# Own order for the last two sequences, a second bank for the last adapter, and five routing groups

## The chip, the cores and the metric

The kernel runs on one core of one Trainium2 chip. The metric is the device time of one execution in microseconds. Engines are named as in the profile: PE (TensorE), DVE (VectorE), ACT (ScalarE), POOL (GpSimd), SP (the DMA-issuing queue).

## What is computed

Eight sequences of 256 tokens, 256 wide, go through two layers. The reference, cut to its core:

```python
x = x + _L0_ffn_ref(_L0_cond_ref(x, ids0, ...))   # layer 0
x = x + _L1_ffn_ref(_L1_cond_ref(x, ids1, ...))   # layer 1
# cond: an adapter per sequence: norm(x + relu(x @ W1[id] + b1) @ W2[id] + b2) * gamma[id] + beta[id]
# L0_ffn: ternary up projection of rounded tokens, depthwise conv of 3 taps, silu,
#         rounding again per token, ternary down projection
# L1_ffn: 16 experts; per token
scores = sigmoid(x @ router.T); choice = scores + bias
# two best of four expert groups (by the sum of each group's two best), four best experts in them,
# weights normalised; out = sum over these of weight * (silu(x @ gate) * (x @ up)) @ down
```

## The kernel before

A sequence is two tiles of 128 tokens. Layer 0 and the adapter and router of layer 1 run as a software pipeline over the sequences: on PE a loop over i issues, for several sequences at once, the stages of the layer-0 adapter (`adapter0_*`), the up projection (`up_pair`), the last conv pair (`conv_pair`), the transposes to tokens (`hidden_by_token`), the transposes back (`quant_by_channel`), the down projection (`ffn_out`), the layer-1 adapter (`adapter1_in`, `_hidden`, `_out`), the transposes of its normalised output (`normed_by_width`) and the router (`logits`). ACT and DVE have loops with the matching stages: on ACT rounding, silu, copies out of PSUM; on DVE the scaling (`hidden_scales`), the residual (`hidden_residual`), statistics and norm (`adapter1_stats`, `adapter1_norm`), and `keep_logits`. Each engine runs its list strictly in the written order and waits on semaphores, so an instruction that waits holds all behind it. The last two turns of the loop hold only the tails of sequences 6 and 7.

Routing is done in groups of sequences (`ROUTE`, L48): `scores` on ACT (sigmoid), then on DVE `group_sums`, `group_ranks`, `top_experts`, `choices`, `weights`; `places` on PE counts the tokens ahead, and `destinations` on DVE gives each token and expert its slot in a DRAM table. POOL's `send` writes the rows there, four indirect DMAs for a tile, in eight row buffers. The first two groups (sequences 0 to 4) are early: from their counts the `list_*` steps on DVE make a list of 24 full expert tiles, so that the expert stage can start while the rest is routed. SP waits for that list (`s_table`) and for the early sends, then loads expert tiles.

The expert stage has 79 tiles of 128 rows, each for one expert: PE transposes the rows (`x_by_width`, L804), gate and up (L813), a transpose (L826), down (L835); ACT copies and takes silu, DVE multiplies and copies. `steps` issues them, and `normed_by_width` and `logits` of the last sequence, and its routing, are put between the first tiles. A last stage sums four terms for each token.

PSUM is cut by hand into eight banks: `p_pair` (two), `p_tok` (four), `p_a` and `p_c` (one each). The layer-1 adapter uses `p_c` for every sequence; `p_a` is the layer-0 adapter's. `keep_clock(bank, n)` issues n matmuls of ones into a bank that nobody reads. Two rounds of 16 stand in the last two turns (L773 to L776), and 6 and 20 around `places(2)` in `start_experts` (L838).

## Time and profile before

| | |
|---|---|
| median of 3 runs | 371.77 us (370.08 to 372.74) |
| the profiled execution | 372.92 us, span 371.0 us |
| busy in the span: PE, DVE, ACT, POOL | 332.7, 271.6, 206.6, 177.0 us |
| mean granted PE clock | 0.954 |
| chain that ended last: PE, DVE, issue, ACT | 57%, 30%, 6%, 5% |

The busy share is an average over stages with different limits: up to about 190 us the two layers' pipeline, then a hand-over, and from about 217 us the expert tiles, which PE fills. A PE instruction of fp32 data shows as two entries for each matmul. A group or timeline entry is given by line; one line of a helper (L901 is every ACT copy) can serve several stages, told apart by the tiles named.

### The profile page before, as it was taken

The numbers are of one execution on the slowest core, as the hardware profiler recorded it, in microseconds if no ns is written. First come the engines' busy times: TensorE is split into PE (matmuls) and PEld (weight loads), VectorE is DVE, ScalarE is ACT, GpSimd is POOL, SyncE is SP. The second block draws the span as 40 slices with busy tenths as digits, with TensorE's granted clock in tenths as the row PEclk, the third lists the DMA queues.
The fourth block names the chain that finished last, engine by engine and source line by source line (L and its number), as shares of the span: only waits on it lengthen the run. The fifth ranks groups of instructions, "written<-read, shape, count | busy, mean of one in ns | idle before, by whom it ended". The sixth has DMA issues, their size and how long they took to land.

```text
span 371.0 us, 7466 instructions
## 1 busy us (share of the span) xinstructions
PE 332.7 (90%) x1916; PEld 253.5 (68%) x1916; DVE 271.6 (73%) x887; ACT 206.6 (56%) x421; POOL 177.0 (48%) x220
## 2 busy tenths in 40 slices
PE   8975888999997959979599898999999999999994
PEld 3542666878785748766476466878888888888841
DVE  0489799999999999999674936784355555555596
ACT  1458587778889835996245347555534334343301
POOL 3610002212121027787635577577777777656540
PEclk9989899999999886999779998999999999999999
DMA  6624337826573006264271295698765553679796
GB/s 216 202 74 96 113 92 247 258 83 189 161 267 73 0 0 126 82 127 138 66 137 43 93 269 169 197 234 259 230 196 150 162 157 125 195 213 367 261 337 226
DMA packets 56119, 61.53 MB, mean 166 GB/s; under 512 B 10754, under 2 KB 51213, under 8 KB 56080
## 3 DMA queue, kind: packets, MB, share of 16 engines
q1 hardware_dynamic: 47440, 41.83, 41.4%
q0 software_dynamic: 6864, 16.86, 12.6%
q10 hardware_dynamic: 1776, 2.38, 1.9%
q8 instruction: 17, 0.28, 0.3%
q14 instruction: 22, 0.18, 0.2%
HBM read 39.85 MB, written 23.15 MB: 170 GB/s over the span
## 4 chain that ended last, share of the span: by engine, by line
PE 57%; DVE 30%; issue 6%; ACT 5%; POOL 1%; DVEq 0%; ACTq 0%; POOLq 0%
PE p_tok L813 18%; PE p_tok L835 9%; PE p_pair L804 5%; DVE cb L1196 4%; PE p_tok L564 3%; PE p_pair L564 2%; DVE cb L1201 2%; DVE gb L1185 2%; DVE q L1210 2%; PE p_c L686 2%; PE p_tok L651 2%; DVE ya L1149 2%; PE p_tok L666 2%; DVE ya L1145 2%; PE p_c L700 1%
## 5 line engine op out<-in xcount | busy, mean ns | idle before, releaser
L813 PE MATMUL p_tok<-gate_up,x1T 128*128 x316 | 82.4, 384 | 0.3 <-ACT x1T L901 0.3
L519 POOL DMA_INDIRECT sent<-rows,dest x64 | 63.9, 998 | 25.2 <-issue 18.0
L1419 DVE SCALAR_TENSOR_TENSOR ya<-zk,act,p_tok 128x128 f32<-128x128 f32 x79 | 27.4, 347 | 55.4 <-ACT zk L1026 54.5
L813 PEld LDWEIGHTS p_tok<-gate_up,x1T 128*128 128x128 f32 x316 | 54.6, 193 | 4.8 <-issue 0.6
L901 ACT ACTIVATE x1T<-p_pair 128x256 f32<-128x256 f32 x79 | 30.1, 383 | 34.6 <-PE p_pair L804 34.6
L835 PE MATMUL p_tok<-down,za 128*128 x158 | 48.4, 388 | 0.0
L1026 ACT ACTIVATE zk<-p_tok 128x128 f32<-128x128 f32 x79 | 22.0, 278 | 35.3 <-PE p_tok L813 34.8
L551 POOL DMA_INDIRECT done<-zb,home x31 | 30.9, 997 | 11.0 <-issue 5.8
L804 PE MATMUL p_pair<-ident,act 128*128 128x128 f32 x158 | 30.3, 275 | 0.0
L835 PEld LDWEIGHTS p_tok<-down,za 128*128 128x128 f32 x158 | 24.1, 192 | 6.9 <-issue 1.1
L498 POOL TENSOR_SCALAR rstd_c<-mv_c 128x2 f32<-128x2 f32 x8 | 2.6, 322 | 55.0 <-DVE mv_c L1140 55.0
L804 PEld LDWEIGHTS p_pair<-ident,act 128*128 128x128 f32 x158 | 22.3, 143 | 7.8 <-issue 0.2
L920 ACT ACTIVATE cb<-gb,convs 128x256 f32<-128x256 f32 x48 | 26.1, 593 | 2.1 <-DVE gb L1185 1.6
L1196 DVE SCALAR_TENSOR_TENSOR cb<-gb,convs,cb 128x256 f32<-128x256 f32 x48 | 23.1, 522 | 0.5 <-ACT cb L920 0.5
L498 POOL TENSOR_SCALAR rstd_a<-mv_a 128x2 f32<-128x2 f32 x8 | 2.6, 330 | 43.5 <-DVE mv_a L1140 43.5
L636 PE MATMUL p_pair<-gb,diag 128*128 128x256 f32 x96 | 22.8, 387 | 0.0
L1185 DVE TENSOR_TENSOR gb<-p_pair,deq_bc 128x512 f32<-128x512 f32 x32 | 22.0, 687 | 0.5 <-PE p_pair L625 0.5
L1201 DVE SCALAR_TENSOR_TENSOR cb<-gb,convs,cb 128x256 f32<-128x256 f32 x48 | 22.4, 507 | 0.0
L625 PE MATMUL p_pair<-qT,ternary 128*128 128x256 bf16 x128 | 21.2, 295 | 1.0 <-ACT act L937 0.9
L940 ACT ACTIVATE act<-cb 128x512 f32<-128x512 f32 x24 | 15.0, 626 | 11.7 <-DVE cb L1201 11.6
L1210 DVE TENSOR_REDUCE q<-p_tok 128x1 f32<-128x1024 f32 x16 | 19.4, 1215 | 1.7 <-PE p_tok L651 1.6
L636 PEld LDWEIGHTS p_pair<-gb,diag 128*128 128x128 f32 x96 | 18.1, 194 | 2.4
(256 smaller groups left out, 747.1 us busy)
## 6 DMA issues: line engine op xcount, KB each, us to landing
act<-sent SPq DMA_DIRECT2D x79, 129.0 KB, 2.5
gate_up<-in_gate_upT SPq DMA_DIRECT2D x4, 1024.0 KB, 6.8
rows<-done SPq DMA_DIRECT2D x8, 512.0 KB, 6.8
sent<-pad SPq DMA_DIRECT2D x17, 129.0 KB
ga<-in_l_gamma SPq DMA_DIRECT2D x16, 128.0 KB, 3.1
be<-in_l_beta SPq DMA_DIRECT2D x16, 128.0 KB, 4.4
down<-in_downT SPq DMA_DIRECT2D x4, 512.0 KB, 8.0
xTb<-in_xT SPq DMA_DIRECT2D x7, 256.0 KB, 3.2
```

Of the source, the lines that this page charges most:

```text
L519: pool.indirect_dma_start(out=sent[:, :], in_=rows[:, t % RT, c, :], in_offset=None, out_offset=bass.IndirectOffsetOnAxis(ap=dest[:, t, c: ...
L551: pool.indirect_dma_start(out=done[:, :], in_=yr[n % YR], in_offset=None, out_offset=bass.IndirectOffsetOnAxis(ap=home[:, n % YR:n % YR + ...
L636: ins = pe.matmul(p_pair[m % 2][:, c * S:(c + 1) * S], diag[:, PE_PAIRS.index(p), c, k, :], gb[m % 2][:, c, k:k + S], start=k == 0, stop=k ...
L804: ins = pe.transpose(p_pair[n % 2][:, k * P:(k + 1) * P], xr[n % XR][:, k * P:(k + 1) * P], ident[:])
L813: ins = pe.matmul(p_tok[:, n % 2 * 512:n % 2 * 512 + 2 * HI], xTe[n % 2][:, k, :], gate_up[:, bass.ds(e, 1), k, :], start=k == 0, stop=k = ...
L835: pe.matmul(y_place(n), hTe[n % 2], down[:, bass.ds(e, 1), :], start=True, stop=True).then_inc(e_y, 1)
L901: return act.activation(o, i_, ACT.Copy)
L1185: dve.tensor_tensor(gb[m % 2][:, :, 1:S + 1], p_pair[m % 2][:, :].rearrange("p (c t) -> p c t", c=2), deq_bc[b % 2][:].rearrange("p (a t) ...
L1196: marks.append(mark(dve.scalar_tensor_tensor(cb[m % 2][:, c, :], gb[m % 2][:, c, 0:S], convs[:, ch, 0:1], cb[m % 2][:, c, :], ALU.mult, AL ...
L1201: ins = dve.scalar_tensor_tensor(cb[m % 2][:, c, :], gb[m % 2][:, c, 2:S + 2], convs[:, ch, 2:3], cb[m % 2][:, c, :], ALU.mult, ALU.add)
L1210: link(dve.tensor_reduce(q[:, 0, :], p_tok[:, j * F:(j + 1) * F], AX_X, ALU.max, apply_absolute_value=True))
L1419: dve.scalar_tensor_tensor(he[n % 2], sg[n % 2], xr[n % XR][:, D + 1:D + 2], p_tok[:, n % 2 * 512 + HI:n % 2 * 512 + 2 * HI], ALU.mult, AL ...
```

## The change

On all engines the last two turns of the loops are replaced by a list written out for sequences 6 and 7. In PE's list the down projection of sequence 6 stands ahead of the transposes of sequence 5's norm, 28 fillers stand behind `places(1)`, and the last adapter's first steps (`adapter1_in(7)`, `adapter1_hidden(7)`) ahead of sequence 6's logits. To allow that, the layer-1 adapter of sequence 7 uses `p_a` (`p_ad1`). The routing group of sequences 5 and 6 is split in two, so there are five groups; `places` of the two middle groups goes to `p_pair[1]` (`places_bank`), with a wait for `destinations(3)` ahead of the second expert tile's transposes, which use that bank. DVE makes the early list later, behind `destinations(2)`. POOL sends in a matching order. The fillers around `places` in `start_experts` are 14 and 6. The last group's indices in the tile steps go from 3 to 4 (not shown).

```diff
-    ROUTE = [(0, 3), (3, 5), (5, 7), (7, 8)]
+    ROUTE = [(0, 3), (3, 5), (5, 6), (6, 7), (7, 8)]
             return p_c if b == 1 else p_a
+
+        def p_ad1(b):
+            return p_a if b == NB - 1 else p_c
+
+        def places_bank(h):
+            if h < EARLY_GROUPS - 1:
+                return p_tok
+            return p_pair[1] if EARLY_GROUPS <= h < len(ROUTE) - 1 else p_a
-            send(1, 0)
-            send(1, 1)
+            for k in range(3):
+                send(1, k)
             rstd(NB - 2, mv_c, rstd_c, s_mvc, s_rsc)
-            send(1, 2)
             send(1, 3)
+            send(2, 0)
             rstd(NB - 1, mv_c, rstd_c, s_mvc, s_rsc)
-            for k in range(4):
-                send(2, k)
+            send(2, 1)
             for k in range(2):
                 send(3, k)
+            for k in range(2):
+                send(4, k)
             def adapter1_in(b):
                 pe.wait_ge(s_x1, TB * (b + 1))
-                if b:
+                if b == 0:
+                    pe.wait_ge(s_deq, 2)
+                elif b < NB - 1:
                     pe.wait_ge(s_lg, b)
                 else:
-                    pe.wait_ge(s_deq, 2)
+                    pe.wait_ge(s_deq, NB)
+                    pe.wait_ge(s_dest, EARLY_GROUPS)
                 for k in range(DK):
                     for j in range(TB):
-                        ins = pe.transpose(p_c[:, k * S + j * P:k * S + (j + 1) * P],
+                        ins = pe.transpose(p_ad1(b)[:, k * S + j * P:k * S + (j + 1) * P],
...
             def normed_by_width(b):
                 pe.wait_ge(s_xf, b + 1)
+                if b == NB - 1:
+                    pe.wait_ge(s_lg, b)
+                out_ = places_bank(h)
                 if h < EARLY_GROUPS - 1:
-                    out_ = p_tok
                     pe.wait_ge(s_x1, TB * p_tok_use["sequence"] + 1)
                     p_tok_use["places"] = h + 1
+                elif h < EARLY_GROUPS:
+                    pe.wait_ge(s_deq, NB)
+                elif h < len(ROUTE) - 1:
+                    pe.wait_ge(s_silu, NP * NB)
+                    pe.wait_ge(s_dest, h)
                 else:
-                    out_ = p_a
-                    pe.wait_ge(s_deq, NB)
-                    pe.wait_ge(s_dest, h)
+                    pe.wait_ge(s_xf, NB)
-            for i in range(3, NB + 4):
+            for i in range(3, NB + 2):
...
-                if i == NB + 2:
-                    keep_clock(p_pair[0][:, :], 16)
-                if i == NB + 3:
-                    keep_clock(p_pair[0][:, :], 16)
...
+            ffn_out(NB - 2, 0)
+            quant_by_channel(NB - 2, 1)
+            conv_pair(NB - 1, 3)
+            ffn_out(NB - 2, 1)
+            places(1)
+            keep_clock(p_pair[0][:, :], 28)
+            hidden_by_token(NB - 1, 0)
+            normed_by_width(NB - 3)
+            hidden_by_token(NB - 1, 1)
+            logits(NB - 3)
+            quant_by_channel(NB - 1, 0)
+            adapter1_in(NB - 2)
+            quant_by_channel(NB - 1, 1)
+            adapter1_hidden(NB - 2)
+            ffn_out(NB - 1, 0)
+            adapter1_out(NB - 2)
+            ffn_out(NB - 1, 1)
+            adapter1_in(NB - 1)
+            adapter1_hidden(NB - 1)
+            places(2)
+            normed_by_width(NB - 2)
+            logits(NB - 2)
+            adapter1_out(NB - 1)
...
+                if n == 1:
+                    pe.wait_ge(s_dest, len(ROUTE) - 1)
...
                 experts(0)
+                keep_clock(p_pair[0][:, :], 14)
+                places(3)
                 keep_clock(p_pair[0][:, :], 6)
-                places(2)
-                keep_clock(p_pair[0][:, :], 20)
...
-            for i in range(2, NB + 3):
+            for i in range(2, NB + 1):
...
+            conv_centre(NB - 1, 2)
+            hidden_integers(NB - 2, 0)
+            hidden_round(NB - 2, 1)
+            hidden_factor(NB - 2, 1)
+            normed_rows(NB - 4, 0)
+            normed_rows(NB - 4, 1)
+            silu(NB - 1, 1)
+            hidden_integers(NB - 2, 1)
+            silu(NB - 1, 2)
+            silu(NB - 1, 3)
+            normed_by_width(NB - 3)
+            hidden_round(NB - 1, 0)
+            hidden_factor(NB - 1, 0)
+            hidden_round(NB - 1, 1)
+            adapter1_x(NB - 2)
+            hidden_factor(NB - 1, 1)
+            hidden_integers(NB - 1, 0)
+            adapter1_relu(NB - 2)
+            scores(2)
+            hidden_integers(NB - 1, 1)
+            normed_rows(NB - 3, 0)
+            normed_rows(NB - 3, 1)
+            adapter1_x(NB - 1)
+            adapter1_relu(NB - 1)
+            normed_by_width(NB - 2)
+            scores(3)
...
-                places = p_tok if h < EARLY_GROUPS - 1 else p_a
+                places = places_bank(h)
...
-                if i - 5 == ROUTE[EARLY_GROUPS - 1][1] - 1:
-                    destinations(EARLY_GROUPS - 1)
-                if i == ROUTE[EARLY_GROUPS - 1][1] + 5:
-                    list_sizes(False)
-                    list_passed(False)
-                    list_experts(False)
-                    list_jumps(False)
-                    list_rows(False)
-                    list_taken()
...
-            choose(2)
+            dequant_pair(NB - 1, 3)
+            choose(1)
+            destinations(1)
+            adapter1_stats(NB - 3)
+            conv_sides(NB - 1, 2)
+            hidden_residual(NB - 2, 0)
+            adapter1_norm(NB - 3)
+            hidden_residual(NB - 2, 1)
+            hidden_scales(NB - 1, 0)
+            hidden_scales(NB - 1, 1)
+            keep_logits(NB - 3)
+            group_sums(2)
+            group_ranks(2)
+            top_experts(2)
+            choices(2)
+            hidden_residual(NB - 1, 0)
+            adapter1_stats(NB - 2)
+            weights(2)
+            hidden_residual(NB - 1, 1)
+            adapter1_norm(NB - 2)
+            destinations(2)
+            list_sizes(False)
+            list_passed(False)
+            list_experts(False)
+            list_jumps(False)
+            list_rows(False)
+            keep_logits(NB - 2)
+            list_taken()
+            group_sums(3)
             adapter1_stats(NB - 1)
-            destinations(2)
+            group_ranks(3)
+            top_experts(3)
+            choices(3)
+            weights(3)
+            destinations(3)
             adapter1_norm(NB - 1)
             steps(0, 2)
...
```

## Rows read from the trace of the kernel before

**Rows 1.** Chain that ended last, in time order: start, length, engine, line; expert tiles.
```profile
237.35 0.87 PE p_tok L813 x4
238.98 0.86 PE p_tok L813 x4
```

**Rows 2.** Windows: stretch, length, busy (count) of PE, PEld, DVE, ACT, POOL; clock; DMA.
```profile
177.00:180.00 3.00, 0.54 (x3) 0.04 (x1) 2.97 (x11) 0.43 (x1) 1.66 (x3) 1.00 0.12 44
180.00:183.00 3.00, 1.32 (x6) 1.15 (x7) 1.59 (x4) 1.09 (x4) 2.39 (x3) 0.57 0.27 91
...
189.00:192.00 3.00, 2.31 (x11) 1.65 (x9) 2.63 (x12) 1.59 (x3) 0.65 (x1) 0.73 0.99 114
182.00:211.00 29.00, 26.62 (x140) 18.91 (x139) 17.73 (x72) 13.08 (x18) 14.68 (x17) 0.85 0.38 93
```

**Rows 3.** Timeline, 155 to 186: start, length, engine, line, out<-in; idle before.
```profile
160.75 1.28 ACT L1014 ACT_TABLE_LOAD   x1
162.05 0.26 ACT L1014 ACTIVATE score<-lg 128x64 f32<-128x64 f32 x1
173.93 3.61 PE L564 MATMUL p_pair<-ones_b 128*128 128x512 bf16 x16
180.10 0.82 ACT L937 ACTIVATE act<-p_pair,convs 128x256 f32<-128x256 f32 x2
180.75 0.88 DVE L1149 SCALAR_TENSOR_TENSOR xf<-yk,rstd_c,be 128x256 f32<-128x256 f32 x2
181.68 1.12 PE L708 MATMUL p_c<-ident,xf 128*128 128x128 f32 x4 [4.14 <-DVE xf L1149]
184.30 1.73 PE L717 MATMUL p_c<-router,xfT 128*128 128x16 f32 x8
184.54 0.48 DVE L1217 SCALAR_TENSOR_TENSOR xs<-p_tok,q,xs 128x256 f32<-128x256 f32 x1 [2.92 <-PE p_tok L666]
```

**Rows 4.** Groups by line: instructions, busy us and mean ns, idle before.
```profile
L519 POOL DMA_INDIRECT sent<-rows,dest x64 | 63.9, 998 | 25.2 <-issue 18.0 <-DVE dest L1348 7.2
L666 PE MATMUL p_tok<-ternary,q2T 128*128 128x256 bf16 x128 | 18.3, 291 | 0.0
L976 ACT ACTIVATE zb<-p_tok,q 128x1024 f32<-128x1024 f32 x16 | 17.8, 1110 | 0.8 <-DVE q L1155 0.5
L901 ACT ACTIVATE x1T<-p_c 128x512 f32<-128x512 f32 x8 | 4.7, 590 | 7.5 <-PE p_c L678 7.5
```

**Rows 5.** Timeline, 186 to 212, second-layer adapter of sequence 6.
```profile
191.06 1.13 PE L686 MATMUL p_c<-x1T,wdn 128*128 128x256 f32 x4 [0.69 <-ACT x1T L901]
196.48 0.76 DVE L1137 BATCH_NORM_STATS2 bn_c<-p_c 128x6 f32<-128x256 f32 x2 [1.23 <-PE p_c L700]
```

**Rows 6.** Windows of single steps; the last four: two-tile routing and its sum.
```profile
187.85:189.46 1.61, 1.61 (x9) 1.61 (x8) 1.54 (x3) 0.00 (x0) 1.30 (x2) 0.50 0.98 55
206.74:210.38 3.64, 3.64 (x13) 2.05 (x14) 3.39 (x20) 1.84 (x2) 1.84 (x2) 1.00 0.30 109
191.08:195.25 4.17, 4.10 (x21) 2.55 (x22) 3.79 (x17) 4.11 (x7) 0.00 (x0) 1.00 0.44 109
168.03:173.33 5.30, 4.61 (x31) 3.58 (x30) 4.82 (x31) 4.79 (x7) 4.08 (x5) 1.00 0.41 147
...
224.78:225.77 0.99, 0.65 (x4) 0.22 (x2) 0.88 (x6) 0.99 (x1) 0.69 (x2) 1.00 0.74 271
...
233.48:235.16 1.68, 1.68 (x33) 1.41 (x32) 1.50 (x11) 0.92 (x3) 0.45 (x1) 1.00 0.44 93
235.59:236.92 1.33, 1.33 (x9) 1.13 (x8) 1.23 (x9) 0.66 (x2) 0.00 (x0) 1.00 0.27 28
sum 7.19, PE 6.63 PEld 5.09 DVE 6.53 ACT 4.46 POOL 3.45; mean PE 1.10 PEld 0.85 DVE 1.09 ACT 0.74 POOL 0.57
```

**Rows 7.** Timeline, from 214: last norm on DVE, its transposes on PE.
```profile
214.45 0.88 DVE L1149 SCALAR_TENSOR_TENSOR xf<-yk,rstd_c,be 128x256 f32<-128x256 f32 x2
218.12 0.60 PE L708 MATMUL p_c<-ident,xf 128*128 128x128 f32 x4
```

More of the change, by code:

```diff
@@ L685, in adapter1_hidden @@
                 for k in range(DK):
-                    ins = pe.matmul(p_c[:, 0:S], wdn[b % 2][:, k, :], x1T[:, k, :], start=k == 0, stop=k == DK - 1)
+                    ins = pe.matmul(p_ad1(b)[:, 0:S], wdn[b % 2][:, k, :], x1T[:, k, :], start=k == 0, stop=k == DK - 1)
                 ins.then_inc(s_zk, 1)
@@ L881, in _ @@
             steps(3, 8)
-            places(3)
+            places(4)
             steps(8, TILES + 2)
@@ L991, in adapter1_x @@
                 act.wait_ge(s_x1T, b + 1)
-                copy(x1T[:].rearrange("p k t -> p (k t)"), p_c[:, :]).then_inc(s_x1Te, 1)
+                copy(x1T[:].rearrange("p k t -> p (k t)"), p_ad1(b)[:, :]).then_inc(s_x1Te, 1)
             def adapter1_relu(b):
                 act.wait_ge(s_zk, b + 1)
-                act.activation(zk[:], p_c[:, 0:S], ACT.Relu, bias=bdn[b % 2][:, 0:1]).then_inc(s_zr, 1)
+                act.activation(zk[:], p_ad1(b)[:, 0:S], ACT.Relu, bias=bdn[b % 2][:, 0:1]).then_inc(s_zr, 1)
             def normed_by_width(b):
@@ L1090, in _ @@
             x_copy(4)
-            scores(3)
+            scores(4)
             gate(3)
@@ L1223, in adapter1_stats @@
                     dve.wait_ge(s_rsc, b)
-                stats(p_c, bn_c, mv_c, s_mvc)
+                stats(p_ad1(b), bn_c, mv_c, s_mvc)
             def adapter1_norm(b):
@@ L1230, in adapter1_norm @@
                     dve.wait_ge(s_rows, TB * b)
-                norm(p_c, yk, xf, mv_c, rstd_c, ga1[b % 2], be1[b % 2]).then_inc(s_xf, 1)
+                norm(p_ad1(b), yk, xf, mv_c, rstd_c, ga1[b % 2], be1[b % 2]).then_inc(s_xf, 1)
             def keep_logits(b):
@@ L1458, in _ @@
             weight_clip(1, w2f)
-            for i in range(2, NB + 3):
+            for i in range(2, NB + 1):
                 run(dequant_pair, i - 2, 3)
@@ L1495, in _ @@
             steps(2, 3)
-            group_sums(3)
+            group_sums(4)
             steps(3, 4)
-            group_ranks(3)
+            group_ranks(4)
             steps(4, 5)
-            top_experts(3)
+            top_experts(4)
             steps(5, 6)
-            choices(3)
+            choices(4)
             steps(6, 7)
-            weights(3)
+            weights(4)
             steps(7, 8)
-            destinations(3)
+            destinations(4)
             steps(8, 10)
```

8 lines of the change are left out of this document (4 added, 4 removed).

## The prediction

> **What bounds the kernel now.** I read the chain that ended last first. From tile 8 on it is one repeated step of the expert stage: a gate-and-up matmul group every 1.63 us [rows 1], PE without a pause to the end. The diff touches nothing there, so I ask only when that stage starts. Before it lies the hand-over from layer 0 to layer 1, 182 to 211 us, and there no engine is full: the windows view has DVE busy 17.73 of 29 us, and PE's granted clock at 0.85 on average [rows 2]. This is the stretch that the change reorders.
>
> The clock comes next. PE ends its 16 fillers at 173.93 + 3.61 = 177.54, waits 4.14 us for the first normalised rows of sequence 5, and starts again at 181.68 [rows 3]. The three-microsecond windows show the clock at 1.00, then 0.57, and 0.73 in the one from 189 [rows 2]. It has two levels, 2.4 GHz and half of that; 0.57 means 2.6 of 3 us at half, 0.73 means 1.6, so it was down from about 180.4 to 190.6. The four transposes at 181.68 took 1.12 us [rows 3], the same four at 218.12 took 0.60 [rows 7]: a price of 1.87 times.
>
> What opens the expert stage is the normalisation of the last sequence. Its DVE norm ends at 214.45 + 0.88 = 215.33, and PE's `normed_by_width(7)` runs at 218.12 [rows 7], behind 20 fillers and the first tile. I follow that one instruction through the new order: all of the tile work behind it keeps its order, so the shift of this start is the shift of the end.
>
> **Part 1: the earlier half of the new order gains.** Up to PE's last convolution the issued order is the same as before. Then `ffn_out(6,1)` goes ahead of the wait for sequence 5, so its residual on DVE, before at 184.54 behind an idle wait of 2.92 us [rows 3], comes right behind the norm of sequence 5 (180.75 + 0.88 = 181.63 [rows 3]), and ends at 182.1. The 28 fillers cost 28 x 3.61/16 = 6.3 us [rows 3], from about 174.5 to 180.9; they stand in time in which PE waited anyway, since the last silu ends only at 180.10 + 0.82 = 180.92 [rows 3]. So they cost nothing and the clock stays up. The transposes of sequence 7 then run 181.0 to 182.1 and the first channel maximum starts at 182.1 in place of 187.85 [rows 6]: 5.7 us won there.
>
> **Part 2: the split group eats it.** Each maximum with its scale takes 1.61 us (187.85 to 189.46) [rows 6], so the second scale is ready at 185.4. ACT rounds to 186.5 (1.11), copies sequence 6's transposes to 187.1 (0.59) [rows 4], PE's down projection takes 1.13 [rows 5] to 188.35, a relu half as wide as that copy (0.5 taken) reaches 188.9. Only then stands `scores(2)`: table load and sigmoid, 160.75 to 162.05 + 0.26 in the trace, 1.56 us [rows 3], to 190.4. DVE, free since 185.6, waits these 4.8 us in `group_sums(2)`, and behind it are queued both residuals of sequence 7 and the statistics of sequence 6.
>
> What the routing of a two-tile group costs stands in the trace as the old last group: six stretches, from sums to destinations, 7.19 us, the first 0.99, the last (row copies, positions, destinations) 1.33, the weights 1.68 [rows 6]. Sums to choices is thus 7.19 - 1.33 - 1.68 = 4.18. The four-tile group took 5.30 for the same part [rows 6]: twice the tokens, 1.27 times the time, so two groups cost some 5 us of DVE more than one over all parts. From 190.4: choices done at 194.6; one residual 0.48 [rows 3]; statistics 1.05 (0.76 and the small aggregates) [rows 5] to 196.1; weights 1.68; second residual to R = 198.2.
>
> At one place a page of the Trainium skill speaks against the change. ScalarE: Activation LUTs, section "What ACT_TABLE_LOAD costs", gives 1283 ns for the load and about 1380 ns more for a drain. The trace has load to sigmoid in 1.30 us, with nothing between [rows 3]. With the page's drain R would be about 199.6 and the end 1.4 us later; I go by the rows.
>
> **Part 3: PE idles without fillers.** PE's up projection with bias rows takes 3.64 us (206.74 to 210.38) [rows 6] and an `ffn_out` 18.3/16 = 1.14 us at most, 1.0 where the clock is up (estimate) [rows 4]. ACT's integers are ready as the relu starts, so `ffn_out(7,0)` ends at 189.5, the up projection of sequence 6 at 193.1, `ffn_out(7,1)` at 194.1. The next instruction, `adapter1_in(7)`, waits for the residual at R = 198.2: 4.1 us of idle PE, as long as the gap that put the clock down before [rows 3], and no `keep_clock` stands in it. That gap lowered it about 2.9 us after its start for about 10.2 us; the same here gives half speed from about 197 to 207.2.
>
> **Part 4: the last adapter, own bank or not.** The other bank lets `adapter1_in(7)` run before sequence 6's logits. From R, at half speed: transposes 1.12 [rows 3], copy 0.6 [rows 4], down projection 1.13 x 1.87 = 2.1, `places(2)` 0.5 (estimate; a dozen 16- to 32-column matmuls), transposes of sequence 6 1.12, copy 0.6, logits 1.73 [rows 3], six hand-overs of 0.05: 8.05, to 206.25. Then the up projection: the 0.95 us until the clock is back do about 0.5 us of full-speed work, and the remaining 3.1 end it at S = 210.3. With the clock up throughout, the same terms are 0.60 + 0.6 + 1.13 + 0.5 + 0.6 + 0.6 + 0.93 + 0.3 + 3.64 = 8.9: S = 207.1. With half speed throughout, 8.05 + 1.87 x 3.64 = 14.9: S = 213.1.
>
> DVE's own path to S: `destinations(2)` waits for `places(2)` until 202.7 (201.2 at full clock), 1.0 more, then the early lists and the taken counts 4.17 [rows 6], a 32-column logits copy 0.2 (estimate), sums 0.99 [rows 6]: 209.1, or 207.6. So S is PE's 210.3, or at full clock DVE's 207.6. These lists were off the path before, in DVE's waits; `scores(3)` needs no second table load, as no silu lies between.
>
> From S on DVE is unbroken: statistics 1.05, ranks to choices 4.18 - 0.99 = 3.2, weights 1.68, destinations 1.33: D = S + 7.2 = 217.5. `places(3)` fits under the weights. Then the norm, 2 x 0.88 [rows 7], and `normed_by_width(7)` at D + 1.83 = 219.3. Against 218.12 [rows 7] that is 1.2 us later. The new wait of `x_by_width(1)` for group 3's destinations also ends at D, and PE's queue behind it (first gate-and-up) is through by D + 1.55, so it adds nothing.
>
> **Edits costed at nothing.** Sends on POOL: one costs about 1.28 us (998 ns and 0.3 of issue) [rows 4], so 12 in a row from 179.5 end at 194.7, before the statistics of sequence 6 at 196.1; the fourth tile's four end at 202.5. If the twelve ran longer, `rstd(6)` and then the norm would be late. The early tile loads on SP, before held by these sends, now wait for the lists, at about 206 to 207; a few us for registers and landing put tile 0 ahead of D. The last group's sends start from the same place in the tile steps, so the late tiles see no difference. The fillers 14 + 6 (4.5 us) lie between S and D.
>
> **How the numbers follow.** The sum shifts the profiled execution from 372.92 (371.0 of span and 1.9 around it) to 374.1. The median of the runs is 371.77, 1.15 lower, so the forecast is 371.77 + 1.2 = 373.0. About 1% (3.7 us) is what a measurement here can tell from no change; bounds are 368.1 and 375.5.
>
> - Forecast: the clock falls in the gap and is back during the last up projection. Chance 0.54; its own range 371.5 to 374.5, the spread of the three runs (about 1.3 either way) around it.
> - Rival A: the clock does not fall, because 4.1 us is just the gap of before and other waits near 2 us did not always lower it. Then S = 207.6, D = 214.8, the start at 216.6: 1.5 us won, 370.3. Against it: the one gap of this length did lower it. Chance 0.17.
> - Rival B, slower: half speed lasts into the tiles. S = 213.1 gives D = 220.3, start 222.1: 4.0 later, 375.8, already over the bound, and each tile at half speed adds 0.87 x 1.63 = 1.4 [rows 1]. It decides if the clock is still down when the up projection ends. Against it stand the 14 + 6 fillers and the 10 us that the old stretch lasted. Chance 0.09.
> - Rival C, faster: the 5.7 us of part 1 arrive whole. DVE was idle 11.3 of 29 us [rows 2]; the extra 5 us of routing would have to fit into such gaps, with ACT reaching `scores(2)` about as soon as DVE asks. The end is 366.1. Against it: the ACT order puts five instructions and a table load ahead of `scores(2)`. It decides if DVE's wait there is under 1 us. Chance 0.12.
> - Rival D: the table load drains ACT, a mechanism of 1.4 us on the path to R; 374.3. The rows show none. This is the page's rule of part 2. Chance 0.03.
> - The rest, 0.05, is unforeseen and mostly within 1%.
>
> Faster by over 1%: C and a little, 0.13. Slower: B and a little, 0.10. Within: 0.77. The range takes in A with its spread and half the way to C's side, and the mild end of B: 369.2 to 375.9, leaving out about 0.2.
>
> **What the profile after will show.** Right: PE's clock 1.00 from 174 to 194; the first maximum of sequence 7 near 182; DVE idle nearly 5 us before the third group's sums; PE idle about 4 us before `adapter1_in(7)` and half clock behind it; `normed_by_width(7)` near 219. Wrong: sums of that group starting by 187 (C), full clock from 196 on (A), tiles 0 to 3 at half speed (B), a gap between table load and sigmoid (D).

## The result, and the profile after

Beside 20 runs of the kernel before (371.45 us median, 369.07 to 372.74), 20 runs of the changed kernel have a median of 372.75 us (370.77 to 376.04). The ratio is 1.0056, 95% interval 1.0037 to 1.0076. The forecast was 1.2 us later; the medians lie 1.3 us apart.

The profiled execution of the changed kernel has a span of 369.8 us and a mean granted clock of 0.953. It enters the hand-over 2.78 us earlier than that of before, from its start-up: the first channel maximum of all is already that much earlier (44.27 against 47.15 us). In the 14 traces used here the second half of sequence 5's norm starts anywhere between 177.97 and 180.96 us, though the work ahead of it is the same. So I count all times of the stage from that row (L1149 of before at 180.75 [rows 3], L1213 of after at 177.97), and write them with a plus sign.

The windows of three microseconds of after (us busy and instructions of PE, PE's weight loads, DVE, ACT and POOL, then PE's granted clock, the DMA share and GB/s):

```profile
core 0: us, PE busy (x) PEld busy (x) DVE busy (x) ACT busy (x) POOL busy (x), PEclk, DMA share, GB/s
177.00:180.00 3.00, 2.52 (x21) 1.91 (x20) 2.88 (x7) 1.38 (x4) 2.39 (x3) 1.00 0.18 65
...
192.00:195.00 3.00, 0.12 (x1) 0.12 (x2) 2.79 (x15) 0.00 (x0) 1.79 (x3) 0.97 0.12 44
195.00:198.00 3.00, 2.31 (x7) 1.73 (x8) 1.64 (x6) 0.60 (x1) 2.13 (x3) 0.50 0.24 88
...
207.00:210.00 3.00, 3.00 (x7) 1.30 (x7) 0.80 (x3) 0.00 (x0) 0.00 (x0) 0.50 0.83 257
210.00:213.00 3.00, 3.00 (x11) 1.16 (x10) 2.66 (x19) 0.00 (x0) 2.11 (x4) 0.69 0.81 214
...
228.00:231.00 3.00, 3.00 (x18) 2.34 (x16) 2.67 (x19) 2.72 (x6) 0.00 (x0) 1.00 0.47 96
```

Where before was at half clock in the first waits of the hand-over (180 to 183 [rows 2]; after is there 2.78 us earlier, in 177 to 180), after stands at 1.00. The drop has moved: PE does almost nothing in 192 to 195, and from 195 to past 210 the clock is at 0.50, 1.2 GHz. In the tiles (228 to 231) after stays at full clock. Before did not, as its window of the same three microseconds shows:

```profile
228.00:231.00 3.00, 3.00 (x11) 2.23 (x10) 2.42 (x17) 1.88 (x4) 2.39 (x3) 0.53 0.72 194
```

The timeline of after, the rows that answer to [rows 3, 6, 7] (start, duration, engine, line, operation; idle time ahead and what ended it in brackets):

```profile
177.97 0.88 DVE L1213 SCALAR_TENSOR_TENSOR xf<-yk,rstd_c,be 128x256 f32<-128x256 f32 x2
178.76 0.48 DVE L1281 SCALAR_TENSOR_TENSOR xs<-p_tok,q,xs 128x256 f32<-128x256 f32 x1
179.32 1.23 DVE L1274 TENSOR_REDUCE q<-p_tok 128x1 f32<-128x1024 f32 x1
...
185.81 1.28 ACT L1052 ACT_TABLE_LOAD   x1
187.10 0.23 ACT L1052 ACTIVATE score<-lg 128x32 f32<-128x32 f32 x1
...
187.37 0.19 DVE L1316 TENSOR_TENSOR choice<-score,rbias 128x32 f32<-128x32 f32 x1 [4.81 <-ACT score L1052]
...
194.35 0.47 DVE L1281 SCALAR_TENSOR_TENSOR xs<-p_tok,q,xs 128x256 f32<-128x256 f32 x1
...
194.88 1.12 PE L690 MATMUL p_a<-ident,xs 128*128 128x128 f32 x4 [4.34 <-DVE xs L1281]
...
202.42 1.20 PE L710 MATMUL p_a<-xs,ident 128*128 128x256 f32 x2
...
207.85 1.22 PE L712 MATMUL p_a<-wup,zk 128*128 128x256 f32 x2
...
209.17 0.76 DVE L1201 BATCH_NORM_STATS2 bn_c<-p_a 128x6 f32<-128x256 f32 x2 [3.75 <-PE p_a L712]
...
217.86 0.66 PE L722 MATMUL p_c<-ident,xf 128*128 128x128 f32 x4 [0.37 <-DVE xf L1213]
```

The first maximum comes at +1.35 (before +7.10): the gain arrives. DVE then waits 4.81 us for the scores of the split group, PE 4.34 us for the residual behind it. The last up projection runs from 202.42 to 207.85 + 1.22 = 209.07, 6.65 us, all of it at half clock. The transposes of the last norm start at +39.89, before at 218.12 - 180.75 = +37.37 [rows 7]: 2.5 us later, the whole gain and more is gone.

All kernels of this study, counted the same way. "Maximum" is the first channel maximum of sequence 7, "stats" the last statistics, "norm" the second half of the last norm, "tile 0" DVE's first gated product; "end" is the span less the start of the norm of sequence 5. The last two columns are medians of the runs and the ratio to before in the same comparison (before was 371.45 beside after, 371.33 beside the e1, e2, e4 and e6 kernels, 370.90 beside e7 to e10, 370.99 beside e11 to e14). Both leave out the runs that took over 1.5% more than the fastest of their kernel: three of e4_no28, two of e6_part1, one each of e8_table, e9_onebank, e10_fillonly and e14_table.

| kernel | maximum | stats | norm | tile 0 | end | us | ratio, 95% interval |
|---|---|---|---|---|---|---|---|
| before | +7.10 | +30.34 | +33.70 | +38.17 | +190.25 | | |
| after | +1.35 | +31.20 | +38.96 | +40.69 | +191.83 | 372.75 | 1.0056 (1.0037 to 1.0076) |
| e1_fill | +1.36 | +26.74 | +34.50 | +36.24 | +187.47 | 368.45 | 0.9941 (0.9914 to 0.9969) |
| e2_four | +1.36 | +27.15 | +34.51 | +36.25 | +187.37 | 367.54 | 0.9895 (0.9859 to 0.9930) |
| e4_no28 | +2.24 | +28.72 | +36.47 | +38.21 | +191.38 | 373.34 | 1.0076 (1.0041 to 1.0111) |
| e6_part1 | +4.30 | +29.55 | +34.98 | +40.27 | +190.99 | 368.73 | 0.9938 (0.9907 to 0.9970) |
| e7_fourfill | +1.37 | +24.17 | +30.49 | +32.23 | +183.32 | 364.78 | 0.9838 (0.9806 to 0.9870) |
| e8_table | +1.76 | +27.58 | +35.33 | +37.07 | +190.54 | 371.63 | 1.0026 (0.9993 to 1.0059) |
| e9_onebank | +1.37 | +28.69 | +36.43 | +38.17 | +190.68 | 372.17 | 1.0039 (1.0006 to 1.0073) |
| e10_fillonly | +4.30 | +29.57 | +35.00 | +40.28 | +191.18 | 369.42 | 0.9975 (0.9940 to 1.0011) |
| e11_oldfill | +4.30 | +26.29 | +29.65 | +31.88 | +182.64 | 365.99 | 0.9886 (0.9847 to 0.9926) |
| e12_six | +7.10 | +30.33 | +33.69 | +35.92 | +186.22 | 368.21 | 0.9936 (0.9910 to 0.9962) |
| e13_gaps | +1.70 | +26.67 | +34.42 | +36.16 | +187.29 | 370.05 | 0.9971 (0.9945 to 0.9996) |
| e14_table | +1.37 | +24.64 | +32.40 | +34.14 | +187.71 | 369.63 | 0.9963 (0.9933 to 0.9994) |

A row is one execution, a median is many, and the start-up alone moves a run by some 2 us: the twelve runs of e1_fill lie at 367.9 to 368.5 (seven) and 370.4 to 370.7 (five), those of e13_gaps at 367.8 and 368.2 (two) and 369.8 to 370.5 (ten), while the two profiles (of runs of 368.29 and 369.84 us) end 187.47 and 187.29 behind a norm that starts at 178.93 and 180.61. Where medians and rows part by less than that, I go by the rows of the stage. With some kernels the runs also differ in their mean granted clock: seven of the ten counted runs of e6_part1 took 367.9 to 369.2 us at 0.964 to 0.975 and three 371.3 to 372.3 at 0.958; of e10_fillonly, six took 366.8 to 369.4 at 0.962 to 0.977 and five 371.1 to 372.2 at 0.958. Both were profiled in a run of the second kind, so their rows behind the drop of the clock, "end" above all, do not stand for their medians.

### The profile page after: what moved, and what is told of

It reads as the page before. It is cut to its first block, busy times and chain, and to the rows that moved or that the text cites. A ratio compares the mean times of both kernels' runs of the same rounds, so it can differ in the third digit from the quotient of the medians.

```text
span 369.8 us, 7508 instructions
## 1 busy us (share of the span) xinstructions
PE 330.0 (89%) x1918; PEld 249.7 (68%) x1918; DVE 275.4 (74%) x919; ACT 206.4 (56%) x422; POOL 176.6 (48%) x220
## 4 chain that ended last, share of the span: by engine, by line
PE 51%; DVE 34%; issue 7%; ACT 5%; POOL 1%; DVEq 0%; ACTq 0%; POOLq 0%
PE p_tok L851 18%; PE p_tok L873 9%; PE p_pair L842 5%; DVE cb L1260 4%; PE p_tok L573 3%; DVE q L1274 3%; DVE cb L1265 2%; DVE gb L1249 2%; DVE ya L1213 2%; DVE bn_c L1201 2%; DVE ya L1209 2%; PE p_c L698 1%; DVE bn_a L1201 1%; DVE yk L1209 1%; DVE q L1234 1%
## 5 line engine op out<-in xcount | busy, mean ns | idle before, releaser
L851 PE MATMUL p_tok<-gate_up,x1T 128*128 x316 | 81.4, 380 | 0.0
```

Source lines behind the costliest of these rows:

```text
L851: ins = pe.matmul(p_tok[:, n % 2 * 512:n % 2 * 512 + 2 * HI], xTe[n % 2][:, k, :], gate_up[:, bass.ds(e, 1), k, :], start=k == 0, stop=k = ...
```

## Experiments

My theory after the first reading had two steps: the split group delays the residual, and the wait that follows lowers PE's clock, which then makes the last adapter long. The rivals were that the clock is a by-product and DVE's routing is the bound, and that the order or the bank, not the clock, carries what the new list wins.

### Fillers in the wait of 4.3 us: e1_fill

```diff
             ffn_out(NB - 1, 1)
+            keep_clock(p_pair[0][:, :], 19)
             adapter1_in(NB - 1)
```

> The changed kernel with 19 fillers (4.3 us) ahead of the last adapter's first transposes, where its trace shows PE idle for 4.34 us and the clock at half from 195 to about 211.9. Theory (the idle PE lowers the clock, and the half-speed up projection sets the start of the tiles): clock 1.00 through that stretch, the last up projection 3.6 us in place of 6.7, the statistics of sequence 7 some 4.5 us earlier, then held by DVE's lists; the time 3 to 4.5 us under the changed kernel, about 368.7. Rival (DVE's split routing alone sets the start, PE's clock is slack): no more than 0.5 us won, 372.3 or above.

Measured: 368.45 us, 0.9941 of before, where after had 1.0056. Windows and timeline of e1_fill:

```profile
198.00:201.00 3.00, 2.31 (x27) 1.95 (x26) 2.10 (x10) 1.07 (x2) 2.39 (x3) 1.00 0.40 138
201.00:204.00 3.00, 3.00 (x10) 1.47 (x8) 2.76 (x11) 0.42 (x2) 2.19 (x3) 0.79 0.25 88
204.00:207.00 3.00, 3.00 (x7) 1.25 (x7) 2.29 (x14) 1.70 (x2) 1.15 (x2) 0.50 0.58 179
```

```profile
195.86 0.66 PE L690 MATMUL p_a<-ident,xs 128*128 128x128 f32 x4 [0.25 <-DVE xs L1282]
...
205.67 0.76 DVE L1202 BATCH_NORM_STATS2 bn_c<-p_a 128x6 f32<-128x256 f32 x2 [0.48 <-PE p_a L712]
```

The residual comes at the same time as in after (norm of sequence 6 at +17.69 against +17.67), only the clock differs, and the last statistics are 4.5 us earlier. Nothing but fillers was added, so this shows that what the wait costs is the clock. It still falls, at about 202.7, behind waits of 0.69 us for two copies; by then DVE is nearly the bound, for it waits only 0.48 us for the up projection.

### The group undivided: e2_four

```diff
-    ROUTE = [(0, 3), (3, 5), (5, 6), (6, 7), (7, 8)]
+    ROUTE = [(0, 3), (3, 5), (5, 7), (7, 8)]
```

The rest of the new order is kept; on DVE the early lists stand in the wait that `scores(2)` left, and the group's routing behind the logits of sequence 6.

> The changed kernel with sequences 5 and 6 in one routing group again (four groups), its routing behind sequence 6's logits, the early lists in DVE's wait behind the logits copy of sequence 5, all else as in the changed order (own bank, 28 fillers). Theory (the split group put about 5 us of DVE work and a 4.8 us wait ahead of the second residual of sequence 7, and by that made PE idle): residual about 3.5 us earlier, no 4 us gap on PE, clock 1.00 from 174 on, the last norm about 6 us earlier than in the changed kernel; time 365 to 367.5. Rival (the split costs nothing that is not hidden, only the missing fillers do): within 1 us of the changed kernel.

Measured: 367.54 us, 0.9895. Timeline and windows of e2_four:

```profile
193.64 0.45 DVE L1277 SCALAR_TENSOR_TENSOR xs<-p_tok,q,xs 128x256 f32<-128x256 f32 x1
...
208.08 0.76 DVE L1197 BATCH_NORM_STATS2 bn_c<-p_a 128x6 f32<-128x256 f32 x2 [1.85 <-issue]
```

```profile
195.00:198.00 3.00, 1.32 (x5) 0.87 (x6) 1.76 (x4) 0.91 (x2) 2.42 (x4) 0.98 0.22 77
198.00:201.00 3.00, 2.31 (x11) 1.91 (x10) 0.00 (x0) 1.88 (x2) 2.39 (x3) 0.50 0.28 101
```

With its norm row at 180.93, the second residual of sequence 7 starts at +12.71; in after it starts at 194.35 - 177.97 = +16.38. So the split, with the list order that goes with it, costs 3.7 us there. But PE then waits in pieces (0.63, 0.69, 1.19 and 0.69 us) instead of at one place, the clock falls all the same, and the up projection takes its 6.65 us again. So the clock of 1.00 that was expected did not come, and the last norm is 4.5 us earlier than in after, not 6.

### Both mended: e7_fourfill

```diff
             ffn_out(NB - 1, 1)
+            keep_clock(p_pair[0][:, :], 4)
             adapter1_in(NB - 1)
+            keep_clock(p_pair[0][:, :], 3)
             adapter1_hidden(NB - 1)
+            keep_clock(p_pair[0][:, :], 7)
             normed_by_width(NB - 2)
+            keep_clock(p_pair[0][:, :], 3)
             logits(NB - 2)
```

(on top of e2_four)

> The new order with four groups, as in e2_four, and 17 more fillers in PE's four waits between the last down projection and the logits of sequence 6 (4, 3, 7 and 3, 0.22 us each). Theory (PE's half clock at 198 to 211 held the last up projection, which took 7 us): clock 1.00 from 174 to 216, up projection of sequence 7 in about 3.7 us, its statistics some 2.5 us earlier against the norm of sequence 5, time about 365.3. Rival (DVE's path through the four-tile routing sets that start as well): statistics at most 0.7 us earlier, time 367 or above.

Measured: 364.78 us, 0.9838, the lowest median of the study; all windows from 171 to 231 stand at 1.00. Timeline of e7_fourfill:

```profile
200.03 0.68 PE L708 MATMUL p_a<-xs,ident 128*128 128x256 f32 x2
...
202.95 0.70 PE L710 MATMUL p_a<-wup,zk 128*128 128x256 f32 x2
...
204.95 0.76 DVE L1201 BATCH_NORM_STATS2 bn_c<-p_a 128x6 f32<-128x256 f32 x2
```

The up projection takes 3.62 us (200.03 to 203.65), and the statistics come with no wait ahead of them: here DVE is the bound. They stand 3.0 us earlier than in e2_four, a little over the 2.5 expected.

### What the fifth group costs at full clock: e13_gaps

```diff
             adapter1_in(NB - 1)
+            keep_clock(p_pair[0][:, :], 3)
             adapter1_hidden(NB - 1)
             places(2)
             normed_by_width(NB - 2)
+            keep_clock(p_pair[0][:, :], 3)
             logits(NB - 2)
```

(on top of e1_fill)

> e1_fill with 6 more fillers: 3 ahead of the last adapter's down projection and 3 ahead of the logits of sequence 6, where PE waits 0.7 us for a copy each time and behind which the clock fell at 202. Theory (five groups leave DVE the bound of this stretch, so the clock is worth little more): clock 1.00 from 174 to 216, last up projection 3.7 in place of 4.7 us, its statistics 0.5 us earlier, time about 367.8: with the clock up in both, the fifth group costs about 3 us against e7_fourfill. Rival (the half clock is still what holds five groups back): 366 or below.

The clock stays at 1.00. The statistics, at +26.67, look hardly earlier than in e1_fill (+26.74), but in this profile the first maximum comes 0.34 us later (+1.70); counted from the maximum they are 0.4 us earlier, about the 0.48 us that DVE waited for the up projection in e1_fill, as expected. Now they come without a wait: with five groups DVE is the bound, as the theory said. The time came out above the expectation, 370.05, for the reason given under the table; the end in the rows, +187.29, is 0.2 us ahead of e1_fill. Against e7_fourfill the fifth group costs 2.5 us at the statistics, 3.9 at the norm and 4.0 at the end. With the 0.3 us of the later maximum taken off, that is some 0.6 more than the 3 expected.

### The second bank: e9_onebank

```diff
         def p_ad1(b):
-            return p_a if b == NB - 1 else p_c
+            return p_c
...
             ffn_out(NB - 1, 1)
-            keep_clock(p_pair[0][:, :], 19)
-            adapter1_in(NB - 1)
-            adapter1_hidden(NB - 1)
-            places(2)
+            keep_clock(p_pair[0][:, :], 26)
             normed_by_width(NB - 2)
+            places(2)
             logits(NB - 2)
+            keep_clock(p_pair[0][:, :], 2)
+            adapter1_in(NB - 1)
+            keep_clock(p_pair[0][:, :], 3)
+            adapter1_hidden(NB - 1)
+            keep_clock(p_pair[0][:, :], 3)
             adapter1_out(NB - 1)
```

This is the edit against e1_fill. With it, `adapter1_in(7)` waits for the copy of sequence 6's logits, ACT's copy of the normed rows of sequence 6 stands ahead of the last adapter's steps, and DVE's `keep_logits(6)` behind `list_sizes`.

> e1_fill with the layer-1 adapter of sequence 7 in the same bank as the others: its first steps on PE and ACT then stand behind the logits of sequence 6, and the copy of those logits on DVE ahead of the early lists. Fillers stand in PE's waits (26, 2, 3, 3). Theory (the second bank only lets 3 us of adapter steps run while DVE normalises sequence 6, and the early lists cover the rest): statistics of sequence 7 1.5 to 2.0 us later than in e1_fill, time about 370.2. Rival (the second bank decides the stage): 4 us or more later, 372.5 or above. Second rival (it does nothing, since DVE's lists are as long): within 0.5 us of e1_fill.

The statistics of e9_onebank and e13_gaps, both at full clock there:

```profile
207.81 0.76 DVE L1202 BATCH_NORM_STATS2 bn_c<-p_c 128x6 f32<-128x256 f32 x2 [2.54 <-PE p_c L709]
```

```profile
207.28 0.76 DVE L1204 BATCH_NORM_STATS2 bn_c<-p_a 128x6 f32<-128x256 f32 x2
```

Behind the norm of sequence 5 (179.12 and 180.61) these are +28.69 and +26.67, and +26.74 in e1_fill: the bank, with the order that it allows, is worth 2.0 us (2.3 with the later maximum of e13_gaps taken off), the upper end of what the theory gave, since with one bank DVE waits 2.54 us for PE again. The time, 372.17, is 2.0 above the expectation. About 1.4 of it is lost in the tiles (tile 0 to end 152.51 us, 151.13 in e13_gaps), where the clock drops (0.82 and 0.61 from 225 to 231); runs with either bank show such a drop. The rest I can't place.

### Where the first half's gain comes from: e4_no28, e6_part1, e10_fillonly

e4_no28 is the changed kernel without its 28 fillers. e6_part1 and e10_fillonly are the kernel before; the first with `ffn_out(6,1)` moved ahead of the wait and 32 fillers in place of 16, the second with the fillers alone:

```diff
                 if i == NB + 2:
-                    keep_clock(p_pair[0][:, :], 16)
+                    ffn_out(NB - 2, 1)
+                    keep_clock(p_pair[0][:, :], 32)
...
-                run(ffn_out, i - 4, 1)
+                if i != NB + 2:
+                    run(ffn_out, i - 4, 1)
```

> The changed kernel without its 28 fillers. Theory (they stand in PE's wait and only keep the clock up): clock 0.50 from about 178 to 188 in that trace, the transposes of sequence 7 at 1.8 us each in place of 1.09, second residual of sequence 7 some 1.5 us later; time 1 to 2.5 us over the changed kernel, about 374.3. Rival (the clock in that stretch is slack, since DVE waits 4.8 us later for the sigmoid anyway): the same within 0.5 us.

> The kernel before with one part of the change alone: the second half of sequence 6's down projection ahead of the wait for sequence 5's norm, and 32 fillers in place of 16 there. Theory (the first part of the new order wins time, and the split group loses it again): clock 1.00 from 174 to 194, first channel maximum of sequence 7 about 3 us earlier (the transposes of sequence 5's norm and its logits still stand ahead of it), and the 3 us reach the end, 368 to 369.5. Rival (the start of the tiles waits for something else, as the early rows' sends or tile 0's landing): within 1 us of before.

> The kernel before with one edit: 32 fillers in place of 16 ahead of the transposes of sequence 5, and no instruction moved. Theory (the drop of the clock in PE's wait there is the larger part of what the first half of the new order wins): clock 1.00 from 174 to about 198, first channel maximum of sequence 7 about 2.5 us earlier against the norm of sequence 5, time about 369.5, 0.5 above e6_part1. Rival (moving the down projection of sequence 6 ahead of the wait is what wins): within 0.7 us of the kernel before, 371.

Windows and timeline of e4_no28, then the timelines of e6_part1 and of e10_fillonly:

```profile
174.00:177.00 3.00, 0.00 (x0) 0.00 (x0) 2.93 (x10) 0.00 (x0) 1.29 (x3) 0.62 0.12 44
...
195.00:198.00 3.00, 1.11 (x4) 0.71 (x4) 2.86 (x12) 0.38 (x1) 2.50 (x3) 0.54 0.12 44
...
201.00:204.00 3.00, 2.31 (x14) 1.58 (x13) 2.73 (x12) 0.60 (x1) 1.69 (x2) 0.83 0.24 88
```

```profile
196.47 1.11 PE L690 MATMUL p_a<-ident,xs 128*128 128x128 f32 x4 [4.34 <-DVE xs L1280]
...
203.19 0.68 PE L710 MATMUL p_a<-xs,ident 128*128 128x256 f32 x2
...
206.11 0.70 PE L712 MATMUL p_a<-wup,zk 128*128 128x256 f32 x2
```

```profile
178.41 0.88 DVE L1151 SCALAR_TENSOR_TENSOR xf<-yk,rstd_c,be 128x256 f32<-128x256 f32 x2
179.21 0.48 DVE L1219 SCALAR_TENSOR_TENSOR xs<-p_tok,q,xs 128x256 f32<-128x256 f32 x1
...
182.71 1.23 DVE L1212 TENSOR_REDUCE q<-p_tok 128x1 f32<-128x1024 f32 x1 [0.73 <-PE p_tok L651]
```

```profile
178.02 0.88 DVE L1149 SCALAR_TENSOR_TENSOR xf<-yk,rstd_c,be 128x256 f32<-128x256 f32 x2
180.53 0.48 DVE L1217 SCALAR_TENSOR_TENSOR xs<-p_tok,q,xs 128x256 f32<-128x256 f32 x1 [1.62 <-PE p_tok L666]
...
182.32 1.22 DVE L1210 TENSOR_REDUCE q<-p_tok 128x1 f32<-128x1024 f32 x1 [0.73 <-PE p_tok L651]
```

In e6_part1 the residual follows the norm at once, in e10_fillonly it comes 1.7 us later, and the maximum stands at +4.30 in both. So moving `ffn_out(6,1)` ahead wins nothing at that place in the old order. In the new order it may be needed, since there the maximum (179.32) stands right behind that residual (178.76 + 0.48 = 179.24) on DVE; no run tells. Of the 5.75 us between before and after, 2.8 are the clock, and the other 2.95 are the transposes of sequence 7 standing ahead of those of sequence 5's norm in PE's list. That last share is what remains; no run made that move alone. Counted the other way round, in the new order, the fillers are worth 0.9 us at that place (e4_no28, +2.24). In time e6_part1 met its 368 to 369.5, and e10_fillonly its 369.5, but with an interval that takes in no change. Both profiles of the old order lose the clock again from 198 to 211.

e4_no28 missed. Its clock was down from about 174.7 to 181.6, not 178 to 188, and its median of 373.34 is 0.6 us above that of after, with intervals that overlap: the 1 to 2.5 us of the theory are not seen, and the rival of no difference is not refuted. Its profile shows something else. Behind the same wait of 4.34 us the clock was down only from about 195.2 to 202.0, 6.8 us. The up projection ran at full clock, 203.19 to 206.81, and tile 0 is 2.5 us ahead of after, though the residual came 1.2 us later. By the end 0.45 us of that is left; the clock drops again in the tiles.

### The table load: e8_table and e14_table

```diff
             silu(NB - 1, 3)
+            act.activation(early[:], ident[:, 0:1], ACT.Sigmoid)
             normed_by_width(NB - 3)
```

(e8_table on e1_fill; e14_table on e13_gaps, with 13 in place of 19 fillers ahead of `adapter1_in(7)`)

> e1_fill with one sigmoid of a single column right behind ACT's last silu, so that the table is loaded while ACT waits for the transposes of sequence 5, and not ahead of the third group's scores. Theory (ACT's way to those scores is on the path: DVE waits 4.8 us for them and is busy from there to the last norm): the wait is 3.5 us, everything behind it 1.3 us earlier, time about 367.2. Rival (the 1.3 us are lost in a later wait of DVE for the last up projection): the start of the last statistics moves under 0.4 us, time about 368.3.

> e13_gaps with the sigmoid of one column behind the last silu, as in e8_table, and 13 in place of 19 fillers ahead of the last adapter, since in e8_table the 19 lasted past the residual that came earlier. Theory (the table load is on the path of five groups): DVE's wait for the third group's scores 3.4 in place of 4.8 us, the last statistics 1.0 to 1.3 us earlier than in e13_gaps, time about 366.6. Rival (another wait takes it back): within 0.4 us of e13_gaps.

Timeline and windows of e8_table, then the timeline of e14_table:

```profile
189.34 0.19 DVE L1319 TENSOR_TENSOR choice<-score,rbias 128x32 f32<-128x32 f32 x1 [3.39 <-ACT score L1054]
...
193.78 4.26 PE L574 MATMUL p_pair<-ones_b 128*128 128x512 bf16 x19
197.88 0.60 PE L691 MATMUL p_a<-ident,xs 128*128 128x128 f32 x4
```

```profile
201.00:204.00 3.00, 2.31 (x13) 1.48 (x12) 2.73 (x12) 0.60 (x1) 1.86 (x3) 0.95 0.26 91
...
228.00:231.00 3.00, 3.00 (x10) 2.25 (x9) 1.90 (x15) 1.72 (x4) 0.00 (x0) 0.50 0.23 65
```

```profile
186.08 0.20 DVE L1321 TENSOR_TENSOR choice<-score,rbias 128x32 f32<-128x32 f32 x1 [3.39 <-ACT score L1056]
```

In both, DVE's wait for the scores fell from 4.8 to 3.39 us, as expected. In e8_table the residual came earlier and found PE busy with fillers: `adapter1_in(7)` starts at +16.92 as in e1_fill (+16.93), with no wait ahead of it. So the 1.3 us were lost on my own edit. That does not account for the whole time, 371.63 us, 3.2 above e1_fill. In the profile the clock fell 1.1 us earlier against the norm than in e1_fill (at about 203.7), and the up projection took 5.77 us in place of 4.87: the statistics are 0.8 us later. In the tiles it fell again, and from tile 0 to the end e8_table takes 153.47 us, e1_fill 151.23. The profiled run, 373.38 us, is one of the five longest of the eleven counted. e14_table, with 13 fillers, starts the statistics 2.0 us and tile 0 2.0 us ahead of e13_gaps (0.3 us of it is that the maximum of e13_gaps came that much later): the table load was on the path. In time it is not seen, 369.63 against 370.05, where 366.6 was expected. In the rows the lead is gone by the end (+187.71 against +187.29): the 13th tile is still 0.8 ahead, behind a drop of the clock to 0.54 in 222 to 225, and most of the rest is lost behind the last tile. What made the second part of that loss was not tried.

### The fillers ahead of tile 0, and the old order at full clock: e12_six and e11_oldfill

```diff
                 places(2)
-                keep_clock(p_pair[0][:, :], 20)
+                keep_clock(p_pair[0][:, :], 6)
```

That is all of e12_six. e11_oldfill has it too, and the 32 fillers of e10_fillonly, and 2, 3 and 3 in the last turn of the loop; no other instruction of the kernel before is moved.

> The kernel before with one edit: 6 fillers in place of 20 behind the places of the third group. In the trace of before the last of the 20 ends at 216.2, while the destinations that the first tile waits for are written at 213.6. Theory (these fillers, not the destinations, started the tiles): first tile about 2.5 us earlier against the norm of sequence 5, time about 369.0. Rival (the first tile's rows, whose loads start at 211.6 in before and take some 3 us, bind next): 0.5 us or less, 371.

> The kernel before, its order of work, its one bank and its four groups kept, with other counts of fillers alone: 32 in place of 16 ahead of the transposes of sequence 5, 2, 3 and 3 in PE's waits of the last turn (behind the logits of sequence 6, ahead of the last adapter's down projection and ahead of its up projection), and 6 in place of 20 behind the places of the third group. Theory (what the versions with more fillers won is the clock, not the order): clock 1.00 from 174 to 216, the last statistics about 27 us behind the norm of sequence 5 (30.3 before), the first tile no longer behind 20 fillers, time 365 to 366, about as e7_fourfill. Rival (the order, the bank or the place of the lists carries the gain of e7_fourfill): 368 or above.

Timeline of before, of e12_six, then of e11_oldfill:

```profile
211.91 4.48 PE L564 MATMUL p_pair<-ones_b 128*128 128x512 bf16 x20
...
213.41 0.17 DVE L1348 CAST dest<-dest_f 128x16 int32<-128x16 f32 x1
...
216.22 0.60 PE L804 MATMUL p_pair<-ident,act 128*128 128x128 f32 x4
```

```profile
212.00 0.95 PE L804 MATMUL p_pair<-ident,act 128*128 128x128 f32 x4 [0.32 <-DVE dest L1348]
```

```profile
206.25 0.76 DVE L1143 BATCH_NORM_STATS2 bn_c<-p_c 128x6 f32<-128x256 f32 x2
...
208.89 0.91 PE L810 MATMUL p_pair<-ident,act 128*128 128x128 f32 x4 [0.36 <-DMA act<-sent]
```

In before the destinations are written at 213.41 + 0.17 = 213.58, but PE is at its fillers until 216.22. In e12_six the destinations release the first tile: tile 0 is 2.25 us earlier than in before with the norm at the same place (+33.69), and the time 2.8 us shorter. (The rows end 4.0 us earlier, mostly because this profile does not lose the clock behind the fourth tile, as that of before does.) In e11_oldfill the statistics come at +26.29, the first tile waits 0.36 us for its rows, and the kernel takes 365.99 us, at the upper end of the expectation. Its interval and that of e7_fourfill overlap, and its profile ends 0.7 us earlier behind the norm. So with the clock kept up, the order, the lists and the bank of e7_fourfill win nothing over the old order that these runs can tell: the second rival falls.

## Why the prediction was right, step by step

The direction was right, and the path to it: the first half gains, DVE waits for the scores of the split group, PE idles, its clock falls, the last adapter is late. The condition on which the forecast stood, the clock back during the last up projection, did not come; that was the condition of rival B. That the medians still moved by 1.3 us, where 1.2 was forecast, is luck: the tiles start 1.3 us later than worked out, and 0.9 us of it was given back where the prediction saw no difference.

- **Part 1** held as forecast: first maximum at +1.35, where the working had 182.1 - 180.75 = 1.35, and clock 1.00 behind the 28 fillers. Without these it is +2.24 (e4_no28), so in the new order they are worth 0.9 us of it. One reason is not shown: it gave the move of `ffn_out(6,1)` a share, and e6_part1 beside e10_fillonly shows none at the maximum in the old order.
- **Part 2** held: DVE waits 4.81 us (4.8), and the residual of the split group releases PE at 194.88 - 177.97 = +16.91, where R was 198.2 - 180.75 = +17.45, half a microsecond better. Rival D, the drain, is refuted: load at 185.81, sigmoid at 187.10, 1.29 us with nothing between, as in [rows 3]. The Trainium skill (ScalarE: Activation LUTs, section "What ACT_TABLE_LOAD costs") gives 1283 ns for the load, and the traces agree with 1.28 us; the drain of about 1380 ns that it adds does not appear between load and sigmoid in any of them.
- **Part 3** held in kind: PE idles 4.34 us (4.1) and the clock falls at about 195, 4.3 us into the wait, where the working had 2.9. Its size failed: the working took the 10.2 us that the low stretch lasted in before; in after it lasts from about 195 to 211.9 (0.69 in 210 to 213 is 1.9 us at half), 17 us. The length of before was no measure for it: e4_no28 has 6.8 us behind the same wait.
- **Part 4** carries the mis-sized term. The up projection was to end its half-speed part after 0.95 us and take 4.05 in all; it took 6.65 at half clock throughout. R was 0.5 us early and the way from R to the up projection 0.5 shorter (7.54 us, worked out 8.05), so the statistics start at +31.20 in place of 210.3 - 180.75 = +29.55. That lies between the forecast and rival B (+32.35). B's condition came, its further step, half speed in the tiles, did not: the clock is at 1.00 from 213 on and the first tile's gate-and-up matmuls start at 216.46. From the statistics to the transposes of the last norm the sum had 7.2 + 1.83 = 9.03 us, measured 217.86 - 209.17 = 8.69. So the tile stage starts 2.5 us later, not 1.2.
- **The sentence that the shift of this start is the shift of the end** failed by 0.9 us, and by chance that brought the number home. Tile 0 is 2.52 us later than before and the 13th gated product 64.90 - 63.31 = 1.59; the spans end 1.58 apart. In these two executions before loses the clock behind PE's wait in the fourth tile (0.53 and 0.90 in 228 to 234) and after does not; in how many runs either does is not recorded. I had read tile steps from tile 8 on [rows 1] and not looked at the clock of tiles 4 to 7.
- **Rival A's path of DVE** is confirmed by e13_gaps: at full clock the statistics were to start at 207.6 - 180.75 = +26.85, measured +26.67. Its price, 1.5 us under before, was too low: the rows end 2.96 lower, half a microsecond from the stage and about 0.9 from the tiles. The medians lie 0.9 apart, with the start-up in them.
- **Rival C's** 366.1 us needed DVE to wait under 1 us for the scores; it waited 4.81. The two kernels that came so low did it otherwise: the group undivided and fillers in four waits (e7_fourfill, 364.78), and the old order with fillers (e11_oldfill, 365.99).
- **Not costed:** the prediction said that the last transposes of before run behind 20 fillers. It compared with that row rightly, but did not say that those fillers held the first tile of before 2.6 us past its destinations (213.58 to 216.22). The change put 6 in their place, and e12_six shows that in before this alone is worth 2.8 us. Behind the places of after (213.74), 20 fillers of 4.48 us would have ended at about 218.2, 2.1 us past the destinations (216.07). By this estimate the change would have lost more without that edit; no run tried it.

## What to carry to other kernels

Ask of every wait of the matmul engine what clock the work behind it will find, not only how long the wait is: here 19 fillers in one wait turned a loss of 1.3 us into a gain of 2.9, and fillers alone, with no instruction moved, won as much, as far as the runs can tell, as a new order that kept it up. Set the count of fillers by the wait that is left, and again after each edit: 14 too many ahead of the first tile cost 2.8 us, and 19 in a wait that had become shorter hid what the edit beside them won. Look at the clock of several runs before you take one profile for the kernel: two kernels here fall into two groups of runs by it. And when work is reordered, read the clock of the stage behind it too, for a drop that is there by chance in one kernel moves the end of the comparison.

## What was not expected of the hardware

- The low clock outlasts its cause. In after PE is idle for 4.34 us and the clock then stays at 0.50 for about 17 us, while PE is busy in all of 201 to 211; in before a wait of 4.14 us [rows 3] was followed by 10.2 us, and in e4_no28 the same wait of 4.34 us by 6.8.
- The clock also falls behind short waits. In e1_fill PE waits 0.25, 0.69 and 0.69 us between 195 and 200, and the clock is at half from about 202.7; with six fillers in two of these waits (e13_gaps) it stays up. But the waits alone do not decide: in the last turn of the old order PE waits 0.37, 0.69 and 0.56 us in before, at full clock throughout, and the same in e6_part1, where the clock is at half behind the second. The down projection between these waits, in before and in e6_part1, shows it in its length:

```profile
205.04 1.13 PE L686 MATMUL p_c<-x1T,wdn 128*128 128x256 f32 x4 [0.69 <-ACT x1T L901]
```

```profile
198.65 2.03 PE L686 MATMUL p_c<-x1T,wdn 128*128 128x256 f32 x4 [0.69 <-ACT x1T L903]
```

- PE's wait in the fourth tile is followed by a drop in some profiles and not in others, and its length does not tell which: 1.75 us in before and e9_onebank (drop) and in e2_four and e7_fourfill (none), 2.10 us in e14_table (drop) and in after (none). Five of the 14 profiles show the drop; what decides stays open.
